# Setup and nodes as one unrolled stage, the tables laid between the tiles, the products two tiles behind, and x requested by ScalarE's queue

### What does this kernel compute?

```python
# x (6250, 256); 100000 edges (src, dst, type), sorted by dst; 4 heads of 64
n   = layernorm(x)
enh = n + 0.1 * query_emb
Q, K, V = enh @ Wq + bq, enh @ Wk + bk, enh @ Wv + bv          # (N, 4, 64)
s = (Q[dst] * (K[src] + 0.2 * rel_w[type])).sum(-1) / 8        # one per edge and head
w = softmax of s over the edges of one dst
agg = segment_sum(w * V[src], dst);  msgs = where(deg > 0, agg, V)
x = x + layernorm(msgs @ Wo + bo + n) * gamma + beta
# then a mixture of 8 experts (256 -> 1024 -> 256, gelu), the two best of a row, added to x
```

### What was edited?

Setup and nodes become one stage `nodes`, with every loop unrolled over turns. The work on the tables stands between the tiles in VectorE's program (`tables(t, k)`), the gathers of the edge records behind tiles 7 to 14 in GpSimd's, and the 16 stores of `dts` from turn 30 in SyncE's; the tables' scratch lies in `g.fin`. ScalarE's queue requests the tiles of x, into 8 buffers (4 before). TensorE's order is products(t - 4), turn_x(t - 2), so that one tile is turned between the turning of a tile and its products. A window of `qtab` is 128 x 64, without the zeros; a step of the edges reads 32 KB of it, 64 KB before, and its scores are 4 matmuls on tiles of 64 rows x 32 columns, 2 on 128 x 64 before. The weights of the first two experts are requested at the start of edges, by ScalarE's queue, and not in setup. In the experts stage GpSimd's loop body ends with a drain.

```diff
--- before.py
+++ after.py
-QREC = P
+QREC = D // P * WIN
...
+DTS_AT = 30
...
-def setup(nc, a, g, s):
+def nodes(nc, a, g, s):
...
+    first, firstw = (part_of(g, i * P * SPC, [ET - 1], I32, g.fin) for i in two)
...
+    xin = [part_of(g, SHARED + i * D, [D]) for i in eight]
+    x1s = [part_of(g, SHARED + (8 + i) * D, [D]) for i in four]
+    xT = [part_of(g, SHARED + (12 + i) * D, [KD, P]) for i in four]
+    kv = [part_of(g, SHARED + (16 + 2 * i) * D, [ROW]) for i in four]
+    xo = [part_of(g, SHARED + (24 + 2 * i) * D, [2, D]) for i in four]
+    qo = [part_of(g, SHARED + (32 + i) * D, [WPT, KD, WIN]) for i in four]
...
+    pr, pc = pkv[1], pq[1][:, 0, 0:KD]
...
+    TURNS = NT + 6
...
+    def load_x(eng, n):
+        eng.dma_start(xin[n % 8], rows(a["x"], n * P, P)).then_inc(x_in[n % 8], 16)
...
+            sp.dma_start(first, spread(a["first"])).then_inc(first_in, 16)
+            sp.dma_start(g.wkv[:, :, 0:D], a["Wk"].rearrange("(c p) n -> p c n", p=P)).then_inc(w_in, 16)
+            sp.dma_start(g.wkv[:, :, D:2 * D], a["Wv"].rearrange("(c p) n -> p c n", p=P)).then_inc(w_in, 16)
+            sp.dma_start(g.wq, a["Wq"].rearrange("(c p) n -> p c n", p=P)).then_inc(w_in, 16)
...
+            for t in range(TURNS):
+                if t == 4:
+                    sp.wait_ge(spare_ok, 2)
+                    sp.dma_start(a["slots"].rearrange("(p r) c -> p (r c)", r=512), spare[:].rearrange("p r c -> p (r c)")).then_inc(spare_out, 16)
+                if t == 5:
+                    sp.wait_ge(zero_ok, 1)
+                    sp.dma_start(rows(a["xn"], NPAD, P), zero[:]).then_inc(spare_out, 16)
+                if t == 10:
+                    sp.wait_ge(wi_ok, 1)
+                    sp.dma_start(a["wtab"].rearrange("(p c) -> p c", p=P), wi[:]).then_inc(wtab_out, 16)
+                if t == 12:
+                    sp.wait_ge(wtab_out, 16)
+                    sp.dma_start(wrow, spread(a["wtab"][0:SQ])).then_inc(row_in, 16)
+                    sp.dma_start(g.wreg[0:1, :], a["wtab"].rearrange("(o n) -> o n", o=1)).then_inc(reg_in, 16)
+                if 0 <= t - 3 < NT:
+                    store_xo(t - 3)
+                if 0 <= t - 6 < NT:
+                    store_kv(t - 6)
+                    store_q(t - 6)
+                if 0 <= t - DTS_AT < SPRAY:
+                    store_dt(t - DTS_AT)
...
+            pool.wait_ge(bo_in, 32)
+            for n in range(NT):
+                b = n % 4
+                pool.wait_ge(x1_ok, n + 1)
+                wait(pool, xo_out[b], 16 * (n // 4))
+                pool.tensor_tensor(xo[b][:, 0, :], x1s[b], g.bo, ALU.add).then_inc(x1b_ok, 1)
+                pool.tensor_tensor(xo[b][:, 1, :], xin[n % 8], g.beta, ALU.add).then_inc(xo_ok, 1)
+                if 7 <= n < 7 + SPC:
+                    c = n - 7
+                    pool.wait_ge(ji_ok, 1)
+                    pool.indirect_dma_start(out=rec[:, c, :], out_offset=None, in_=a["edges"],
+                                            in_offset=bass.IndirectOffsetOnAxis(ap=ji[:, c:c + 1], axis=0)).then_inc(recs_in, 16)
...
+            def tables(t, k):
+
+                if (t, k) == (0, 0):
+                    v.wait_ge(first_in, 16)
+                    tick(v.tensor_single_scalar(firstw, first, 5, ALU.arith_shift_right))
+                elif (t, k) == (0, 1):
+                    ready()
+                    v.wait_ge(consts_ok, 2)
+                    tick(v.tensor_tensor(key, firstw, keyj, ALU.add))
+                elif t in (1, 2, 4, 5):
+                    ready()
...
+                elif (t, k) == (3, 0):
+                    v.wait_ge(pr_ok, 1)
+                    v.wait_ge(b_in, 48)
+                    tick(v.tensor_tensor(cq[:], pc, bqc[:], ALU.add))
+                    v.tensor_tensor(g.ckv, pr, bkv, ALU.add).then_inc(g.c_ok, 1)
...
+                elif (t, k) == (20, 0):
+                    v.wait_ge(recs_in, 16 * SPC)
+                    v.tensor_copy(srcf, rec[:, :, 0:P]).then_inc(src_ok, 1)
...
+            for t in range(TURNS):
+                if t < NT:
+                    stats_of(t)
+                if 0 <= t - 2 < NT:
+                    rs_of(t - 2)
+                if t < NT:
+                    tables(t, 0)
+                    mv_of(t)
+                if 0 <= t - 2 < NT:
+                    x1_of(t - 2)
+                tables(t, 1)
+                if 0 <= t - 5 < NT:
+                    keep(t - 5)
...
+            def q_of(n):
+                act.wait_ge(pq_ok, n + 1)
+                wait(act, qo_out[n % 4], 16 * (n // 4))
+                for c in range(KD):
+                    last = act.activation(qo[n % 4][:, :, c, :], pq[n % 2][:, c, :].rearrange("p (w n) -> p w n", n=WIN),
+                                          ACT.Identity, bias=g.ncq[:, c:c + 1], scale=-SCALE)
+                last.then_inc(qo_ok, 1)
...
+            for n in four:
+                load_x(act, n)
+            act.wait_ge(g.c_ok, 1)
+            for t in range(TURNS):
+                if t == 3:
+                    act.wait_ge(g.c_ok, 3)
+                if 4 <= t + 4 < NT:
+                    wait(act, xo_ok, t - 3)
+                    load_x(act, t + 4)
+                if 0 <= t - 1 < NT:
+                    sd_of(t - 1)
+                if 0 <= t - 5 < NT:
+                    q_of(t - 5)
+                if 0 <= t - 3 < NT:
+                    xT_of(t - 3)
...
+            pe.wait_ge(wide_ok, 2)
+            pe.wait_ge(w_in, 48)
...
+            last.then_inc(pr_ok, 1)
+            pe.wait_ge(g.gp, 2)
+            for t in range(2, TURNS):
+                if t == 5:
+                    pe.wait_ge(g.c_ok, 3)
+                if 0 <= t - 4 < NT:
+                    products(t - 4)
+                if 0 <= t - 2 < NT:
+                    turn_x(t - 2)
+                if t == 24:
+                    pe.wait_ge(src_ok, 1)
+                    for c in range(SPC):
+                        last = nc.tensor.transpose(pidx[c // 4][:, c % 4, :], srcf[:, c, :], g.ident[:])
+                        if c % 4 == 3:
+                            last.then_inc(pidx_ok, 1)
...
-def nodes(nc, a, g, s):
...
+            for e in range(EARLY):
+                load_w(act, a, g, e)
...
                 pe.wait_ge(q_in[b], t.turn * 128 + t.slot // 4 * 64 + 64)
                 pe.wait_ge(kT_ok, t.n * 2 + 2)
+                pe.sem_inc(pe_seen, 1)
                 for i in four:
-                    for c in range(KD):
-                        last = nc.tensor.matmul(psc[p][c * HD:(c + 1) * HD, i, :], q[b][:, i, c * HD:(c + 1) * HD], kT[p][:, i, c, :],
-                                                start=False, stop=True, tile_position=(0, c * HD), skip_group_check=True)
+                    for h in range(HEADS):
+                        c, at = h // 2, slice(h % 2 * HD, (h % 2 + 1) * HD)
+                        last = nc.tensor.matmul(psc[p][h * WIN:(h + 1) * WIN, i, :], q[b][at, i, c * WIN:(c + 1) * WIN], kT[p][at, i, c, :],
+                                                start=False, stop=True, tile_position=(h % 2 * HD, h * WIN), skip_group_check=True)
                 last.then_inc(sc_ok, 1)
 
...
             def body(t):
                 gather(t + 4)
                 add(t)
+                pool.drain()
...
-                    with Scope(nc, "setup") as s:
-                        setup(nc, a, g, s)
                     with Scope(nc, "nodes") as s:
                         nodes(nc, a, g, s)
```

More of the change, by code:

```diff
@@ L190, in rows @@
     return ap[bass.ds(first, count), :]
-def setup(nc, a, g, s):
+def nodes(nc, a, g, s):
     sb, ps, sem = s.sb, s.ps, s.sem
-    relw = sb("relw", [P, P])
-    left = [part_of(g, SPARE + 10 * D + i * P, [P]) for i in range(2)]
+    two, four, eight = range(2), range(4), range(8)
+    relw = part_of(g, SPARE + 16 * D, [P])
+    left = [part_of(g, SPARE + 10 * D + i * P, [P]) for i in two]
     penf = part_of(g, SPARE + 11 * D, [2, HEADS, WIN])
-    qcol = sb("qcol", [P, KD])
     qwide = part_of(g, SPARE + 12 * D, [KD, P])
-    bqc = sb("bqc", [P, KD])
@@ L202, in setup @@
     bkv = part_of(g, SPARE + 13 * D, [2 * D])
[L203 to L209, removed]
@@ L210, in setup @@
-    tri, ones = part_of(g, SPARE + 15 * D, [P]), part_of(g, SPARE + 15 * D + P, [P])
[L211 to L214, removed]
+    tri, ones = part_of(g, SPARE + 15 * D, [P]), part_of(g, SPARE + 15 * D + P, [P])
+    qcol, bqc, cq = sb("qcol", [P, KD]), sb("bqc", [P, KD]), sb("cq", [P, KD])
+    first, firstw = (part_of(g, i * P * SPC, [ET - 1], I32, g.fin) for i in two)
+    key, keyj = (part_of(g, (2 + i) * P * SPC, [ET - 1], F32, g.fin) for i in two)
@@ L215, in setup @@
+    hit, wf = (part_of(g, (4 + i) * P * SPC, [SQ], F32, g.fin) for i in two)
+    wrow = part_of(g, 6 * P * SPC, [SQ], I32, g.fin)
+    near, srcf = (part_of(g, (7 + i) * P * SPC, [SPC, P], F32, g.fin) for i in two)
+    rec = part_of(g, 9 * P * SPC, [SPC, 3 * P], I32, g.fin)
```

(226 more changed lines are left out.)

257 lines of the change are left out of this document (34 added, 223 removed).

### Where does the old version spend its time?

How to read it: one execution, slowest core, us unless ns; L and a number is a source line. 1 busy time by engine, 2 the same in 40 slices (tenths; PEclk the granted TensorE clock), 3 DMA queues, 4 the chain that set the end, 5 groups by cost and what they waited for, 6 DMA issues and landing times. The chain is left out here.

```text
span 2512.8 us, 81476 instructions
## 1 busy us (share of the span) xinstructions
PE 2027.7 (81%) x23367; PEld 1654.0 (66%) x23368; DVE 1544.6 (61%) x4706; ACT 1287.4 (51%) x5596; POOL 1474.9 (59%) x1413
## 2 busy tenths in 40 slices
PE   1886677777777777777777776754999999999997
PEld 0554556565555656565555655643999999999997
DVE  4343688888888888888888877851333333333332
ACT  0554466666666666666666667851333333333332
POOL 2332777777777777777777750672444444454453
PEclk9999899999999999999999998966999999999999
DMA  5776888888888888888888889935222222222221
GB/s 177 239 252 228 272 274 274 271 274 272 272 274 272 274 272 273 272 273 273 273 273 272 273 242 253 202 76 166 40 36 38 39 36 37 39 36 37 39 36 26
DMA packets 425763, 468.51 MB, mean 186 GB/s; under 512 B 103350, under 2 KB 344118, under 8 KB 425556
## 3 DMA queue, kind: packets, MB, share of 16 engines
q0 software_dynamic: 102208, 286.18, 39.2%
q1 hardware_dynamic: 315604, 168.89, 24.3%
q10 hardware_dynamic: 7872, 12.58, 1.4%
HBM read 399.48 MB, written 67.99 MB: 186 GB/s over the span
## 5 line engine op out<-in xcount | busy, mean ns | idle before, releaser
L649 POOL DMA_INDIRECT g_we<-kvtab,g_idx x980 | 938.0, 957 | 316.0 <-issue 298.4
L1535 ACT ACTIVATE experts_hT<-experts_ph,experts_gb 128x128 f32<-128x128 f32 x840 | 239.9, 369 | 501.1 <-PE experts_ph L1560 501.0
L1449 POOL DMA_INDIRECT out<-experts_y,experts_to x105 | 250.7, 2388 | 368.5 <-DVE experts_y L1495 346.8
L1560 PE MATMUL experts_ph<-experts_xT,experts_w1t 128*128 128x128 f32 x3360 | 395.9, 276 | 0.0
L1560 PEld LDWEIGHTS experts_ph<-experts_xT,experts_w1t 128*128 128x128 f32 x3360 | 387.3, 193 | 0.1
L1571 PE MATMUL experts_py<-g_we,experts_hT 128*128 x1680 | 380.2, 379 | 1.6 <-ACT experts_hT L1535 0.8
L720 ACT ACTIVATE g_we<-edges_ppT 128x512 f32<-128x512 f32 x245 | 146.2, 597 | 435.8 <-PE edges_ppT L821 435.8
L786 PE MATMUL edges_prel<-g_we,g_relp 64*128 64x256 bf16 x1470 | 124.4, 274 | 285.3 <-DVE g_we L663 275.9
L728 ACT ACTIVATE g_we<-edges_psc,edges_nm 128x128 f32<-128x128 f32 x980 | 345.2, 370 | 7.0 <-DVE edges_nm L672 7.0
L1571 PEld LDWEIGHTS experts_py<-g_we,experts_hT 128*128 128x128 f32 x1680 | 311.2, 190 | 40.1 <-issue 2.2
L700 DVE TENSOR_TENSOR g_we<-edges_pk,g_we 128x512 f32<-128x512 f32 x490 | 315.7, 686 | 24.9 <-PE edges_pk L799 11.9
(11 more groups left out here) (186 smaller groups left out, 2820.4 us busy)
## 6 DMA issues: line engine op xcount, KB each, us to landing
g_we<-qtab SPq DMA_DIRECT2D x980, 64.0 KB
edges_dt<-dts SPq DMA_DIRECT2D x245, 64.0 KB
g_we<-kvtab,g_idx POOLq DMA_INDIRECT x980
xx<-g_we SPq DMA_DIRECT2D x49, 256.0 KB, 2.2
kvtab<-g_we SPq DMA_DIRECT2D x49, 256.0 KB, 2.6
qtab<-g_we SPq DMA_DIRECT2D x49, 256.0 KB, 2.8
g_we<-W ACTq DMA_DIRECT2D x12, 1024.0 KB, 13.7
g_we<-xx SPq DMA_DIRECT2D x12, 1024.0 KB, 8.8
```

Source lines behind the costliest of these rows:

```text
L649: pool.indirect_dma_start(out=kv[n % 8][:, i, :], out_offset=None, in_=a["kvtab"], in_offset=bass.IndirectOffsetOnAxis(ap=g.idx[:, 4 * n + ...
L1449: pool.indirect_dma_start(out=a["out"], out_offset=bass.IndirectOffsetOnAxis(ap=to[t.slot][:, 0:1], axis=0), in_=y[t.slot][:], in_offset=N ...
L1535: last = act.activation(hT[b][:, m, :], ph[b][j][:, m % 4, :], ACT.Gelu, bias=gb[t.slot % 4][:, 2 * KD + m:2 * KD + m + 1])
L1560: last = nc.tensor.matmul(ph[b][j][:, m % 4, :], w1t[b][:, c * H + m * P:c * H + (m + 1) * P], xT[b][:, c, :], start=(c == 0), stop=(c == ...
```

### How long did it take before?

| what | value |
| --- | --- |
| time, median of 3 runs | 2518.89 us (2516.46 to 2521.77) |
| profiled execution | 2515.55 us, its span 2512.8 us, mean granted clock 0.97 |
| PE busy | 2027.7 us (81%), 23367 matmuls |
| DVE busy | 1544.6 us (61%) |
| ACT busy | 1287.4 us (51%) |
| POOL busy | 1474.9 us (59%) |
| first store of a table of setup (`dts`) issued | 39.26 us |
| first load of a tile of x issued | 54.99 us |
| 150 to 200 us (nodes): PE, DVE, ACT, POOL busy; DMA share; GB/s | 43.08, 21.00, 27.93, 18.93 us; 0.77; 253 |
| 800 to 1200 us (edges): PE, DVE, ACT, POOL busy; DMA share; GB/s | 312.62, 328.53, 257.89, 303.28 us; 0.89; 273 |
| 1750 to 2513 us (experts): PE busy; DMA share | 747.45 us; 0.24 |

### What happened to the run time?

Faster: a run takes 3.0% less time than it did.

The changed kernel takes 2443.02 us (median of 4 runs, 2441.47 to 2443.08), against 2517.68 us for the kernel before beside it: a ratio of 0.9701 (95% interval 0.9684 to 0.9718), 74.7 us less. The forecast was 2459 us with a range of 2438 to 2486 us, so the time lies inside it, 16 us under its middle. The span of the profiled execution is 2439.7 us, 73.1 us less than before.

A forecast was written before the change was run, and what follows sets the result against it. It took TensorE to bind the nodes tiles and GpSimd's gathers the edges, with TensorE's loop nearly as long. Sum: 2519 - 64 + 5 = 2460 us; predicted 2459 us, 8 in 10 between 2438 and 2486 us.

The forecast's parts named there:

- The start: Start of nodes: first product near 17 us, not 61.66 us, with x requested at once; about 45 us gained.
- The tile: Steady nodes tiles: two tiles of distance hide TensorE's 0.47 us wait; about 3.15 us a tile, 20 us over 49 tiles.
- The tables' price between the tiles: Nodes stage: VectorE's counts and the tables' stores between tiles may cost 5 us of the tiles' gain.
- The edges: Edges stage: length kept by GpSimd's unbroken gathers, about 1233 us, and new scores at about 1.1 us; weights charged 5 us.
- the feared 1.9 us: Edges' scores: 64-row tiles run only two at a time, loop grows 0.8 us, time about 2655 us; no separate chance.
- two rivals: Edges: GpSimd's 980 gathers, about 1233 us, against TensorE's loop with VectorE, called nearly as long; no chance given.
- The drain: Experts stage: the drain sits on GpSimd, which idles there; no term in the sum.
- The forecast's own terms ahead of the edges: Before the edges: about 45 us from the start, 20 us from the tiles, up to 5 us lost to tables.
- 64 us: Nodes stage: predicted to end about 64 us earlier, the amount subtracted in the forecast's sum.

### Why was the prediction right, and where its terms were off?

**The main cause.** The kernel is faster because the edges' first gather starts at 162.6 us and no longer at 250.7 us. Two things made most of that, each shown by undoing it alone: the work on the tables beside the tiles (put ahead of them again: the first gather starts 26.5 us later, and the kernel takes 2468.6 us, 25.6 us more) and the products two tiles behind the turning (put back to one: the first gather starts 36.4 us later, and the kernel takes 2476.4 us, 33.4 us more). The remaining 25 us of the 88 are the barrier, the stores of `dts` and the first load of x between the two stages of old, some 18 us, and a shorter end of the stage, 6.4 us; these two were read from the traces only.

**The start: right.** The forecast had the first product at 17 us and 45 us gained; it starts at 16.71 us, and 45.0 us were gained. VectorE, GpSimd and SyncE's queue carried the tables while TensorE waited for nothing of them, and the constants' product, which had run at 18.3 us already, was the true start of the tiles.

**The tile: the mechanism right, the size off.** The forecast took TensorE's wait of 0.47 us for ScalarE's copy as the whole price and expected about 3.15 us a tile and 20 us in all. A tile takes 2.82 us, and the stretch from the first product to the edges' gather shrank by 43.2 us: 36.7 us between the first and the last product, the rest behind it. The wait in a row starts only where the modelled end of the last matmul lies, and with another tile between them the products started 0.17 us ahead of such an end (turning at 120.96 us for 0.38 us, products at 121.17 us). Start to start, the turning and the products behind it are 0.86 us apart when the copy stands between them and 0.21 us apart when another tile's turning has been done before, and the products become 0.11 us shorter besides. So a dependence between two short groups cost TensorE 0.76 us and not 0.47 us. The Trainium skill, "Perfetto Trace Analysis", section "Tensor Engine Instruction (MATMUL, LD_WEIGHTS)", says that TensorE's end times are estimated from the size of the instruction and a delay of SBUF, and not observed; the start ahead of a modelled end agrees. The Trainium skill's page "TensorE: Matmul & The Clock Gate", section "Step-by-step: what each phase is for", has the drain of one matmul overlap the fill of the next when they follow without a gap; that may be part of the 0.29 us lost beyond the named wait, but no run here separates drain and fill, and what makes up the 0.29 us stays open.

**The tables' price between the tiles: too high.** I had charged 5 us for the counts on VectorE and the stores between the tiles. With the tables in front, the time from the first product to the edges' gather is 145.4 us, against 145.9 us with them in between: they cost next to nothing there. TensorE was busy throughout from 60 to 140 us and VectorE for 61% of it, so VectorE had room. The 16 stores of `dts` stood between the tiles in both kernels, and what they cost was not measured by itself.

**The edges: this step failed.** The forecast said that GpSimd's unbroken gathers bind the edges, that the scores in their new form take as long as the old ones, and that the experts' weights cost 5 us. The edges became 21.6 us longer, 1276.6 us against 1255.0 us. First, the weights: with them moved to the end of the stage, the first turning of K comes 9.5 us sooner behind the first gather, the edges take 11.6 us less and the kernel 10.3 us less (2432.7 us). Half of that I had allowed for. Second, the pace: 5.094 us a quad, 5.048 us before. With the weights away it stayed at 5.098 us; with the old form of Q and of the scores alone put back it was 5.051 us and the kernel took 2435.3 us, 7.8 us less. 0.046 us over 245 quads are 11 us. The 32 smaller matmuls take no longer than the 16 larger ones, 1.08 us busy against 1.09 us, so twice as many run at a time and the feared 1.9 us did not come. But the maxima behind them start later, 1.26 us behind the start of the scores and not 1.21 us, on the loop of one-hots, relation term, turning, scores and maxima between VectorE and TensorE, in which no other step moved. Why the scores are handed over later no run shows. That loop, and not GpSimd, sets the pace of the changed kernel: from 500 to 1150 us no row of any engine waits for a gather, and GpSimd's gathers, mostly 0.95 us with a gap of 0.30 us, would allow four in 5.00 us (an estimate from these rows). In the kernel before every gather of quads 48 to 191 took 0.95 to 0.97 us, and four of them 5.05 us start to start, level with its loop; which of the two bound there is open. I took the engine that never waits for the one that binds, where two rivals stood level.

**The drain: put at nothing, and it gained.** I had put it at nothing, since GpSimd idles among the experts. It gained: without it, the time from GpSimd's last scatter to the end is 10.2 us, with it 3.6 us, and the kernel took 2448.3 us, 5.3 us more.

**The sum: near in part by luck.** The forecast's own terms ahead of the edges make 45 + 20 - 5 = 60 us, but it went on with 64 us; 4 us of it stand in no term. The edges' first gather came 88 us earlier, 24 us more than the 64: the start held, and the tiles gave 23 us more than the 20 us of their term, with no 5 us to pay for the tables. The edges cost 17 us more than the 5 us allowed, and the experts gave 7 us that no term had. 24 - 17 + 7 = 14 us are most of the 16 us by which the forecast was too high: errors of 24 us and 17 us stood against each other, and that the time came out so near the forecast is luck.

### What carries over to other kernels?

Read the price of a wait from the starts of the instructions around it, not from the idle time in the row: for two short groups on TensorE the gap was 0.65 us where the row named 0.47 us, and one more tile between producer and consumer took it all away. Two chains of work that both need nearly the whole period of a loop have to be compared start to start over a hundred turns before one of them is called the bound; and a smaller record is no gain by itself: halving Q's windows saved 0.9 us in the nodes stage and some 5 us at the start of the edges, but the form of the scores that came with it cost 11 us of pace. Work that lands at the start of a stage which begins with its own transfers delays its first dependence, so ask where the 4 MB would meet nobody; here the end of the stage was better by 10 us.

### What did the runs show that I had not expected?

- The DMA share of the profile does not stop at 1, so a share near 1 did not tell of a limit here. From 60 to 140 us it was 0.98 with 304 GB/s in the changed kernel and 1.06 with 351 GB/s with the full stores of Q, at the same pace of the tiles.
- A stage's end costs less when GpSimd drains as it goes: 3.6 us against 10.0 and 10.2 us behind the last scatter.
- In most quads of the edges one gather of the four is stretched, and each time it is one that begins just before VectorE's sums: in 124 of the changed kernel's 144 quads from 48 to 191 one took 0.98 to 1.13 us and began 0.07 to 0.23 us before them. In the same quads of the kernel before none took over 0.97 us. Two of them with GpSimd's and VectorE's rows of the changed kernel, by timeline:

```profile
602.15 1.05 POOL L679 DMA_INDIRECT g_we<-kvtab,g_idx  x1 [0.30 <-issue]
...
607.25 1.07 POOL L679 DMA_INDIRECT g_we<-kvtab,g_idx  x1 [0.30 <-issue]
```

```profile
602.30 1.23 DVE L718 SCALAR_TENSOR_TENSOR edges_acc<-edges_acc,edges_cor,edges_pav 128x64 f32<-128x64 f32 x4
...
607.42 1.22 DVE L718 SCALAR_TENSOR_TENSOR edges_acc<-edges_acc,edges_cor,edges_pav 128x64 f32<-128x64 f32 x4
```

  Its neighbours take 0.94 to 0.96 us. With this stretch GpSimd keeps step with the loop, whether the last gather of a quad starts about 7.2 us ahead of the quad's turning (weights at the end) or 11 us ahead (changed kernel), so the lead alone does not tell which engine binds. Whether the sums hold the gather was not tried.
